# A recurrent decoder's gate scans, share, state terms and idle matmuls in another order

## The edit

VectorE and TensorE take the gates in the order R, Z, N instead of R, N, Z. VectorE makes the share before the maximum instead of after it. The state terms go from the beginning of the half (for the updated group) to its end (for the attended group, whose gates come in the next half), and the two remainders of the state that they read move with them into the half before. Of the idle matmuls, the three ahead of the input terms go, and two stand behind the state product.

```diff
--- before.py
+++ after.py
@@ -1317,18 +1317,20 @@
                             e.wait_ge(s_reset_zero, 2 * GROUPS)
                             idle(g, 10)
                             e.wait_ge(s_others, GROUPS)
+                        else:
+                            idle(g, 2)
                     if upd:
                         g, t, k = upd
-                        state_terms(g, k)
                         prob_total(g, k)
                         gate(R, g)
+                        gate(Z, g)
                         gate(N, g)
-                        gate(Z, g)
                     if att:
                         g, t, k = att
                         score(g, k, upd[2] if upd else None)
-                        idle(g, 3 if upd else 6)
+                        idle(g, 0 if upd else 6)
                         input_terms(g, t)
+                        state_terms(g, k)
 
                 all_steps(e, half)
 
@@ -1384,11 +1386,11 @@
                 def half(att, upd):
                     if upd:
                         g, t, k = upd
-                        state_part(g, 2, k)
                         prob_part(g, 1, k)
                         prob_part(g, 2, k)
                     if att:
                         g, t, k = att
+                        state_part(g, 1, k)
                         e.wait_ge(s_hp, k)
                         e.tensor_tensor(args[:, g, :, :], enc_pre[:, g * GB + HG:(g + 1) * GB, :],
                                         hp[:, g, HG:GB].rearrange("p (b o) -> p b o", o=1).broadcast_to([P, HG, S]),
@@ -1400,15 +1402,15 @@
                                         ALU.add).then_inc(s_total, 1)
                         e.wait_ge(s_total, k)
                         e.reciprocal(steps[:, g, :, TERMS], total[:, g, :]).then_inc(s_inv, 1)
+                    if att:
+                        g, t, k = att
+                        state_part(g, 2, k)
+                    if upd:
+                        g, t, k = upd
                         e.wait_ge(s_inv, k)
                         scan_gate(g, R, k)
+                        scan_gate(g, Z, k)
                         scan_gate(g, N, k)
-                    if att:
-                        g, t, k = att
-                        state_part(g, 1, k)
-                    if upd:
-                        g, t, k = upd
-                        scan_gate(g, Z, k)
                         e.wait_ge(s_tr, k)
                         e.wait_ge(s_arg[N], k)
 
@@ -1416,16 +1418,16 @@
                                              reset[:, g, :, :].rearrange("p b n -> p (b n)"),
                                              arg_new[:, g, :, :].rearrange("p b n -> p (b n)")[:, PARTS - 1::TERMS], 0.0,
                                              ALU.mult, ALU.add).then_inc(s_newarg, 1)
+                        e.wait_ge(s_neg_h, k)
+                        e.wait_ge(s_tz, k)
+                        e.tensor_scalar(mix_steps[:, g, :, MIX - 1], tz[:, g, :], 1.0, None, ALU.subtract).then_inc(s_share, 1)
                     if att:
                         g, t, k = att
                         e.wait_ge(s_score, k)
                         e.tensor_reduce(neg_max[:, g:g + 1], rep_ps[g], AX.X, ALU.max, negate=True).then_inc(s_max, 1)
                     if upd:
                         g, t, k = upd
-                        e.wait_ge(s_tz, k)
-                        e.tensor_scalar(mix_steps[:, g, :, MIX - 1], tz[:, g, :], 1.0, None, ALU.subtract).then_inc(s_share, 1)
                         e.wait_ge(s_new, k)
-                        e.wait_ge(s_neg_h, k)
                         e.wait_ge(s_share, k)
                         both = state[:, g, 0, :, :].rearrange("p b n -> p (b n)")
                         e.tensor_tensor_scan(both, mix_steps[:, g, :, :].rearrange("p b n -> p (b n)"), both, 0.0,
```

## The computation

```python
def step(h, x_t):
    hid = jnp.broadcast_to(h[:, None, :], (Bn, Sn, Hn))
    combined = jnp.concatenate([hid, enc_hiddens], axis=2)
    score = jnp.tanh(jnp.einsum('bsk,kh->bsh', combined, W_att))
    score = jnp.einsum('bsh,h->bs', score, V_att[:, 0])
    attn = jax.nn.softmax(score, axis=-1)
    context = jnp.einsum('bs,bsh->bh', attn, enc_hiddens)
    inp = jnp.concatenate([x_t, context], axis=1)
    gz, gr, gh = jnp.split(inp @ Wi + b, 3, axis=1)
    rz, rr, rh = jnp.split(h @ Uh, 3, axis=1)
    z = jax.nn.sigmoid(gz + rz)
    r = jax.nn.sigmoid(gr + rr)
    hh = jnp.tanh(gh + r * rh)
    h_new = z * h + (1.0 - z) * hh
    return (h_new, h_new)
_, outs = jax.lax.scan(step, last_hidden, jnp.swapaxes(dec_seq, 0, 1))
```

## Where the time went without the edit

| what | value |
|---|---|
| time, median of 3 runs | 1120.03 us (1120.01 to 1120.68) |
| time of the profiled execution | 1121.22 us, span 1119.5 us |
| busy share of the span | PE 86%, PEld 71%, DVE 71%, ACT 55%, POOL 22% |
| window 800 to 1000 us, busy | PE 194.71, PEld 171.25, DVE 157.34, ACT 135.84, POOL 24.17 us |
| granted TensorE clock | 0.939 over the span; 1.00 in 380 to 1080 us; 0.60 in 1080 to 1119 us |

### Profiler output for the unedited kernel

The page is one execution under the profiler, slowest core; times in us unless marked ns, Lnnn a source line. Parts: engine busy times, 40 slices in busy tenths (PEclk is TensorE's granted clock), DMA queues, the critical chain, the costliest instruction groups (busy, mean ns, idle before and its releaser), DMA issues. The chain is left out here.

```text
span 1119.5 us, 62572 instructions
## 1 busy us (share of the span) xinstructions
PE 965.9 (86%) x25126; PEld 794.5 (71%) x25127; DVE 799.2 (71%) x4268; ACT 620.0 (55%) x2240; POOL 244.9 (22%) x724
## 2 busy tenths in 40 slices
PE   5766539999189999999999999999999999999972
PEld 2554415555058888888888888888888888888861
DVE  4887543444557777777777777777777777777777
ACT  4343213333036666666666666666666666666640
POOL 3343154666321111111111111111111111111111
PEclk9798569999689999999999999999999999999995
DMA  9700821110100000000000000000000000000000
GB/s 292 234 1 1 122 75 32 36 35 24 50 1 1 0 0 0 0 0 0 0 0 0 0 0 0 0 0 0 0 0 0 0 0 0 0 0 0 0 2 19
DMA packets 31603, 25.88 MB, mean 23 GB/s; under 512 B 10205, under 2 KB 24426, under 8 KB 31322
## 3 DMA queue, kind: packets, MB, share of 16 engines
q1 hardware_dynamic: 30074, 22.49, 7.8%
q0 software_dynamic: 1504, 3.09, 0.9%
HBM read 19.91 MB, written 5.66 MB: 23 GB/s over the span
## 5 line engine op out<-in xcount | busy, mean ns | idle before, releaser
L1284 PE MATMUL pair<-prob,enc_gate 128*128 128x24 bf16 x9216 | 271.9, 183 | 0.0
L1284 PEld LDWEIGHTS pair<-prob,enc_gate 128*128 128x128 bf16 x9216 | 251.5, 96 | 0.0
L1236 POOL TENSOR_TENSOR hall<-state,halves 128x4 f32 (+1 forms) x256 | 52.6, 206 | 673.1 <-DVE state L1431 673.1
L1344 ACT ACTIVATE bent<-enc_pre,hp 128x128 f32<-128x128 f32 x512 | 177.7, 394 | 8.4
L1309 PE MATMUL pair<-enc_gate,ident_bf 128*128 128x384 bf16 x781 | 171.6, 329 | 0.0
L1393 DVE TENSOR_TENSOR args<-enc_pre,hp 128x256 f32<-128x256 f32 x256 | 108.9, 426 | 62.0 <-ACT hp L1341 54.6
L1293 PE MATMUL pair<-bent,V_rows 128*32 128x128 f32 x2048 | 109.0, 285 | 18.5
L1341 ACT ACTIVATE hp<-pair 128x4 f32<-128x4 f32 x256 | 44.4, 174 | 141.8 <-PE pair L1249 141.8
L1302 PEld LDWEIGHTS pair<-V_rows,bent 128*32 128x32 f32 x8192 | 120.9, 111 | 0.0
L1302 PE MATMUL pair<-V_rows,bent 128*32 128x1 f32 x8192 | 115.6, 171 | 0.0
L1381 DVE TENSOR_TENSOR_SCAN arg<-steps,pair 128x24 f32<-128x24 f32 x512 | 102.4, 200 | 9.1 <-DVE steps L1402 0.3
(11 more groups left out here) (244 smaller groups left out, 1698.1 us busy)
## 6 DMA issues: line engine op xcount, KB each, us to landing
W_sb<-in_L_ffn_W_dram SPq DMA_DIRECT2D x8, 1024.0 KB, 9.7
rows<-slots_in SPq DMA_DIRECT2D x31, 64.5 KB, 1.8
slots_in<-zeros SPq DMA_DIRECT2D x1, 1984.0 KB, 20.2
moe_g<-in_L_ffn_gamma_dram SPq DMA_DIRECT2D x1, 1024.0 KB, 20.0
moe_b<-in_L_ffn_beta_dram SPq DMA_DIRECT2D x1, 1024.0 KB, 13.0
gathered<-y_tok SPq DMA_DIRECT2D x8, 128.0 KB, 2.4
resid<-in_x_dram SPq DMA_DIRECT2D x1, 512.0 KB, 4.1
ctx_tok<-in_ctx_dram SPq DMA_DIRECT2D x1, 512.0 KB, 5.3
```

The source lines that it names most:

```text
L1284: last = e.matmul(gate_copies(c, g), enc_gate[:, g * CHUNKS + q, i, at:at + H], parts.broadcast_to([P, COPIES, PARTS, GB]), start=False, s ...
L1344: e.activation(bent[:, g, j, :], enc_pre[:, g * GB + j, :], ACT.Tanh, bias=hp[:, g, j:j + 1])
```

## Timing with the edit

Run time went down by 2.4%.

| | before | after |
|---|---|---|
| time, median | 1120.02 us (1119.35 to 1120.68) | 1093.79 us (1092.33 to 1094.08) |
| ratio | | 0.9763, 95% interval 0.9746 to 0.978 |
| span of the profiled execution | 1119.5 us | 1091.7 us |
| busy share of the span: PE, DVE, ACT | 86%, 71%, 55% | 87%, 74%, 56% |
| mean time of a half (first to last state scan, by 255) | 751.5 / 255 = 2.947 us | 726.2 / 255 = 2.848 us |

The kernel is 2.4% faster, 26.2 us by the medians. The halves account for 751.5 - 726.2 = 25.3 us of it.

What follows compares the result with a forecast made beforehand. The decoder bounds the kernel: 256 halves of 2.94 us. The two paths balance 0.10 to 0.18 us lower a half; 0.12 us times 256 is 31 us, giving 1089 us, range 1070 to 1112.

Steps and rivals of the forecast that it cites:

- the 0.29 us: Path from maximum to state scan: with the share made ahead, 0.50 us shrinks to the maximum's 0.21 us pitch, 0.29 less.
- the balance that was forecast: Score path and gate path balance at an estimated 2.75 to 2.85 us a half, 0.10 to 0.18 below before.
- the score path: From state scan to next maximum in a half: 2.94 us less 0.50, so 2.44 us.
- the gate path: From the previous maximum over probability remainders, gates and N's last scan to the state scan: 3.0 us.
- The terms that the prediction names for the gate path: Maximum to remainders' end 1.09 us, to gates 0.05, gate loads 1.20, N's scan 0.23, two steps 0.18 and 0.21, handovers 0.12.
- the three idle products as work "off any chain": On TensorE, state terms replace three idle products (0.5 us), claimed to lie off any chain.
- moving the state terms: On TensorE, two idle products (0.33 us) replace state terms (0.31 us) ahead of the gates, which start no later.
- The strongest way to slower: Thinner idle work drops the clock at times: 0.98 us gate loads double in a tenth of halves, 25 us lost, 1145 us.

## Review

### Why the direction and the size came out, and what the prediction had wrong

**Main cause: the share left the path from the maximum to the state scan.** VectorE makes three things in this order before the change: the maximum of the scores, the share (made from the gate Z; it sets how candidate and old state are mixed), and the state scan (the new state). The prediction said that the scan thereby began 0.50 us behind the maximum, and that this recurred in each of 256 halves. That is right. The distance fell to 0.27 us, the mean half from 2.947 to 2.848 us, the kernel from 1120.02 to 1093.79 us. With the share alone put back behind the maximum the kernel took 1117.98 us against 1118.95 us of the kernel before on the same chip: nothing was left of the gain.

**That only a part of the 0.29 us comes back: right, but not by the balance that was forecast.** The prediction let two paths balance: the score path (2.44 us from a state scan to the next maximum) and the gate path (3.0 us from a maximum over exponential, probability remainders, gates, N's scan and the new candidate to the next state scan). They measured 2.41 us (802.60 to 804.94, and the 0.07 us from score to maximum of the kernel before) and 3.07 us (802.33 to 805.40), and their mean would be 2.74 us. An ordinary half takes 2.80 us. What sets it is the gate path alone: the maximum comes behind the new argument and the share in VectorE's order and starts at 805.13, although the score ends at 804.94. With the gates back in the order R, N, Z, where the share comes later, the maximum followed it and the half was 2.90 us. That the forecast of 2.75 to 2.85 us holds this value is in part luck.

**The sizes of the terms.** The terms that the prediction names for the gate path (1.09, 0.05, 1.20, 0.23, 0.18, 0.21 and 0.12) add up to 3.08 us, not to its 3.0; the 3.07 us measured bears out the terms and not the sum. From the first gate load to N's scan it took 1.13 us (803.47 to 804.60), forecast 1.20. From N's scan to the state scan it took 0.80 us (804.60 to 805.40), forecast 0.74; the largest miss is the handover from N's scan to the new argument, 0.10 us (804.85 to 804.95). The 2.94 us that the prediction took for a half is a mean: every fourth half also turns the loop. Before the change such a half took 3.05 to 3.08 us beside 2.91, after it 2.96 us beside 2.80 or 2.81, so that the mean lies 0.04 us above an ordinary half in both. The gain was forecast as 0.12 us a half and 31 us; it was 0.10 us and 26 us.

**The step that was wrong: the three idle products as work "off any chain".** In the kernel before, the state product started 0.05 us behind the end of the state scan, so they were off the chain there, but with little to spare. Once the share was ahead, TensorE's own round from score over idle products and input terms to the state product came out as the longer chain. With share and gate order as in the change, but the state terms and the three idle products as they had been, the kernel gained only 0.67% (1111.86 us), and the state product started 0.20 us behind the end of the state scan instead of 0.05. With one of the three taken out of that kernel it took 1096.43 us. The forecast came out because the change happens to move this work too. The mistake was to look for the chain that bound before, and not for the next one just below it: that round took 2.87 us a half where it bound, 0.04 us below the 2.91 us of an ordinary half of the kernel before, so hardly more than that was to be had with the idle products where they were.

**What moving the state terms is worth by itself: nothing that the runs can tell.** The prediction gave it no gain, and the kernel with the state terms at the head of the half and two idle products ahead of the input terms has the ratio 0.9778 (0.9761 to 0.9794), against the change's 0.9763 (0.9746 to 0.978).

**The gate order is needed.** The prediction took it as given that N is the last scan, and put no price on it. With the order R, N, Z put back alone the kernel took 1110.57 us, 0.9% less than the kernel before: the share then waits for the tanh of the last scan, and holds the maximum behind it. So with the share undone 0.1% is left of the 2.4%, with the old TensorE round 0.7%, with the old order 0.9%. None of the three was run alone.

**The strongest way to slower was real, but not at this amount of idle work.** The prediction feared that the granted clock would fall at times, and priced it at some 25 us, with gate loads that double. The clock stayed at 1.00 through the decoder with two idle products a half. Without them it fell to 0.50, the 1.2 GHz level, some 3 us behind the first state scan and stayed there: 1258.55 us in one run, 137 us above the kernel before on the same chip. The gate loads took 1.51 us instead of 0.98 there, which is half as much again and not double; the price is far higher because the clock doesn't come back.

### What to carry to other kernels

An in-order engine that serves two interleaved chains joins them: an operation ready early should be issued ahead of one that comes late and isn't its source, and the operation that feeds it (here Z's scan) has to move forward with it. The order joins them again in its new place: here the maximum now waits for the new argument and the share. When a binding chain is cut, search the trace for the next chain of nearly the same length, also among work that nobody reads. Filler that keeps the clock up costs nothing in a wait of the engine that the critical chain sets anyway. Between two steps of a chain it costs nothing only while that chain stays the shorter one: here two products fitted there (1096.43 us) and three did not (1111.86 us).

### What the runs showed of the hardware

The granted clock hung on very little work. With two idle matmuls in a half of 2.80 us it was 1.00; without them, and with nothing else changed, it fell to 0.50 and stayed there to the end of the decoder. It fell although TensorE was busy in 1.76 of 2.00 us in the window ahead of the fall and in 2.00 of 2.00 us in the one that holds it, and although its longest wait near there was 0.6 us. That is one run; the kernel with the state terms at the head and no idle product in a full half fell likewise, some 6 us behind its first state scan, and took 1273.11 to 1277.91 us in four runs. In these traces the busy time of the records does not tell whether the clock holds: between 600 and 800 us it was 199.46 of 200 us at 0.50 and 198.35 of 200 us at 1.00. The Trainium skill, page "TensorE: Matmul & The Clock Gate", section "A second HAM failure mode: psum-queue depth-cycling", tells of a kernel whose short idle times between groups of matmuls let the clock drop, and of its moving back and forth between the two levels. The traces here agree as to the short idle times (0.6 us at most), but not as to the moving: after the fall no window of 200 us shows anything but 0.50.

At the low clock a kernel with less work for TensorE was slower by 15% than one with more (1258.55 against 1093.79 us), for idle work alone. The 36 weight loads of the gates took 1.51 us there and 0.98 us at 1.00.

A handover between two engines or two dependent operations took 0.03 to 0.05 us in most places (800.63 to 800.66 from ScalarE's hp to VectorE), but 0.10 us from N's scan to the new argument, from the maximum to the exponential (802.61 to 802.71), and from Z's tanh to the share with the old order (803.90 to 804.00). In the program each of these three waits for two semaphores; the state scan also waits for two and took 0.03 us, so the cause is left open.
